# Attention and mixture of experts on one core: softmax division on stored results instead of on TensorE's way, third key block in two halves

## What was changed

The products with `pick_sums`, `normalise` and `features` go. The raw results of a stage, as they lie in `av_sb`, are stored to DRAM (`att_raw`). Once for each sequence the sums are read back as 128x64, inverted, stored, and read back broadcast to 128x512; the results are read back with features on the partitions and multiplied by the inverses (`divide`), which gives `a_T` without a transpose. For the last two sequences this is done within the first six expert steps.

The third query block of the maxima and the third key block of the scores are filled in two halves by `third_blocks`: half 0 of both, then, after a semaphore that counts half 0 done, half 1 of both. There are five fills of `mx_pair` for a stage instead of six (its buffers now alternate by the running count) and ten of `st_banks` instead of twelve. The value products of key block 2 come directly behind those of block 1.

The router's logits become 8 products of 8 output rows by 512 tokens (two times four, on four column groups), copied out and transposed in steps 4 to 6. Fills called `keep_busy`, whose results are not read, stand on TensorE before the first stage and in the first three. The first sequence's operands are loaded by group, half of them from ScalarE's queue, and VectorE normalises the second sequence before it takes the statistics of the third. The output projection is one product of whole f32 for each sequence instead of three of split parts. The splitting of the shared weights on GpSimd starts at expert step 8 instead of 0.

```diff
-OFF_DIAGONAL = [[(3, 0), (1, 3 * P)], [(2, 0)]]
-NMX = 6
-ST_PARTS = [[(0, 0)], [(3, 0), (1, P)], [(2, 0)]]
+OFF_DIAGONAL = [(3, 0), (1, 3 * P)]
+NMX = 5
+ST_PARTS = [[(0, 0)], [(3, 0), (1, P)]]
+THIRD = [(2, 0), (3, 1)]
 ...
+            def keep_busy(bank_pair, count):
+                for i in range(count):
+                    pe.matmul(bank_pair[:, i % 2, :], ident_bf[:], mask_qk[:], start=True, stop=True, skip_group_check=True)
 ...
+            def third_blocks(m, n, half):
+                w = 2 * P
+                if half == 1:
+                    pe.wait_ge(half_done, min(m + 1, GROUPS) + max(n + 1, 0))
+                if m < GROUPS:
 ...
+                    if half == 0:
+                        pair_free(m, 4)
 ...
+                    for k in range(2):
+                        j = 2 * half + k
+                        ins = pe.matmul(pair[:, k, half * w:(half + 1) * w], q_st[buf][32 * j:32 * j + 31, g, 2 * P:3 * P],
+                                        k_st[buf][32 * j:32 * j + 31, g, 0:w], start=(half == 0), stop=True, skip_group_check=True)
+                    ins.then_inc(mx_full if half else half_done, 1)
+                if n >= 0:
 ...
+                    for u in range(2):
+                        i, j = ST_NO["S", n, 8 + u], THIRD[u][half]
+                        if half == 0:
+                            pe.wait_ge(st_free, i - 2)
+                        ins = pe.matmul(st_banks[:, i % 3, half * w:(half + 1) * w], k_st[buf][32 * j:32 * j + 32, g, 2 * P:3 * P],
+                                        q_st[buf][32 * j:32 * j + 32, g, 2 * P:S], start=(half == 0), stop=True, skip_group_check=True)
+                        if half == 1:
+                            ins.then_inc(st_full, 1)
+                    if half == 0:
+                        ins.then_inc(half_done, 1)
 ...
-                if s + 1 < GROUPS:
-                    ins = pe.transpose(av_bank[0:HG * NB, TOK:TOK + P], neg_max[:, (s + 1) % NG].rearrange("p h n -> p (h n)"), ident[:])
-                if s >= 2:
-                    for k in range(NB):
-                        ins = pe.matmul(av_bank[:, k * HV:(k + 1) * HV], av_sb[s % 2][:, k * P:(k + 1) * P],
-                                        pick_sums[:].rearrange("p h c -> p (h c)"), start=(k == 0), stop=True, skip_group_check=True)
-                ins.then_inc(t_full, 1)
+                pe.transpose(av_bank[0:HG * NB, 0:P], neg_max[:, (s + 1) % NG].rearrange("p h n -> p (h n)"), ident[:]).then_inc(t_full, 1)
 ...
                     values(s - 1, 1)
-                if maxima:
-                    max_scores(s + 2, 4)
-                if scored:
-                    scores(s, (10, 11))
-                if valued:
                     values(s - 1, 2)
-                if maxima:
-                    max_scores(s + 2, 5)
-                if scored:
-                    scores(s, (8, 9))
+                third_blocks(s + 2, s, 0)
+                third_blocks(s + 2, s, 1)
 ...
-                for n in range(NT):
-                    ins = pe.matmul(st_banks[:, i % 3, n * NX:(n + 1) * NX], xnT[:, n * P:(n + 1) * P], gate[:],
-                                    start=(n == 0), stop=True, skip_group_check=True)
+                for c in range(4):
+                    ins = pe.matmul(st_banks[32 * c:32 * c + NX, i % 3, :], gate[:], xnT[:, (4 * half + c) * S:(4 * half + c + 1) * S],
+                                    start=True, stop=True, skip_group_check=True)
 ...
+            def raw_out(n):
+                sp.wait_ge(av_out, n + 1)
+                sp.dma_start(att_raw[n], av_sb[n % 2][:]).then_inc(raw_st[n % 2], 16)
+            def raw_in(b):
+                heads = att_raw[NG * b:NG * (b + 1)].rearrange("g (j c) s -> (g j) c s", c=32)
 ...
+                sp.dma_start(sums[:], heads[:, D, :]).then_inc(sums_ld, 16)
+                sp.dma_start(a_raw[b % 2][:], heads[:, 0:D, :]).then_inc(raw_ld[b % 2], 16)
 ...
+            def invert(b):
+                dve.wait_ge(sums_ld, 16 * (b + 1))
+                dve.reciprocal(sums[:], sums[:]).then_inc(inv_done, 1)
+            def divide(b):
 ...
+                dve.tensor_tensor(a_T[:], a_raw[b % 2][:], a_inv[:], ALU.mult).then_inc(att_done, 1)
 ...
-                pe.matmul(res_bank[:], wout_hi[:], a_hi[par][:], start=False, stop=False)
-                pe.matmul(res_bank[:], wout_lo[:], a_hi[par][:], start=False, stop=False)
+                pe.matmul(res_bank[:], wout[:], a_in[par][:], start=False, stop=False)
 ...
-                pe.matmul(res_bank[:], wout_hi[:], a_lo[par][:], start=False, stop=True).then_inc(res_done, 1)
```

More of the change, by code:

```diff
@@ L77, in second_misc @@
         fills += [("xT", s + EARLY)]
[L78 to L81, removed]
+    if s == 4:
+        fills += [("lg", 0)]
+    if s in (5, 6):
+        fills += [("lt", s - 5)]
     if s == 12:
@@ L91, in score_fills @@
     for s in range(-2, GROUPS):
-        scored = [("S", s, u) for u in (2, 3, 0, 1, 6, 7, 4, 5, 10, 11, 8, 9)] if s >= 0 else []
+        scored = [("S", s, u) for u in (2, 3, 0, 1, 6, 7, 4, 5, 8, 9)] if s >= 0 else []
         order += scored[0:4] + first_misc(s) + scored[4:] + second_misc(s)
@@ L192, in attention_moe_kernel @@
         av_sb = [sb(f"av_sb{i}", [P, S], F32, attn) for i in range(2)]
-        a_tok = sb("a_tok", [P, NB, E], F32, attn)
+        lgT = [sb(f"lgT{i}", [P, S], F32, attn) for i in range(2)]
+        sums = sb("sums", [P, H * S // P], F32, attn)
+        a_raw = [sb(f"a_raw{i}", [P, S], F32, attn) for i in range(2)]
+        a_inv = sb("a_inv", [P, S], F32, attn)
         a_T = sb("a_T", [P, S], F32, attn)
@@ L308, in reduced, with pair_of, first_strips_in @@
             return NMX * n + u + 1
+        def pair_of(n, u):
+            return mx_pair[(NMX * n + u) % 2]
         def loads(b):
-            return 16 * STRIPS * (b // NBUF + 1)
+            return 16 * STRIPS * (b // NBUF + (1 if b % NBUF else 0))
+        def first_strips_in(engine, c, groups):
+            hi, lo, strip = ((q_hi, q_lo, q_st), (k_hi, k_lo, k_st))[c]
+            for g in groups:
+                for r, part in enumerate((hi, hi, lo) if c == 0 else (hi, lo, hi)):
+                    engine.dma_start(strip[0][r::4, g, :].bitcast(F32), part[g::4, :].bitcast(F32)).then_inc(first_ld[g], 16)
         @block.sync
@@ L384, in _ @@
                 if s % 4 == 2 and s >= 6:
-                    attended_out((s - 6) // 4)
+                    raw_in((s - 6) // 4)
+                if s >= 2:
+                    raw_out(s - 2)
+                if s % 4 == 0 and s >= 8:
+                    inverse_out((s - 8) // 4)
+                if s % 4 == 1 and s >= 9:
+                    inverse_in((s - 9) // 4)
+                if s % 4 == 3 and s >= 11:
+                    attended_out((s - 11) // 4)
                 if s == 17:
@@ L403, in pair_rows @@
                 return t[bass.ds(start, PR), :].rearrange("(k p) e -> p k e", p=P)
+            raw_out(GROUPS - 3)
+            attended_out(B - 3)
+            inverse_out(B - 2)
+            raw_out(GROUPS - 2)
             sp.wait_ge(scattered, 16 * 2 * NT)
@@ L414, in expert_pair @@
                 sp.dma_start(xg[par][:], pair_rows(sorted_x, n + 2)).then_inc(xg_ld[par], 16)
-            with sp.Fori(0, NPAIR // 2 - 1) as i:
+            expert_pair(0, 0)
+            raw_in(B - 1)
+            expert_pair(1, 1)
+            attended_out(B - 2)
+            inverse_out(B - 1)
+            expert_pair(2, 0)
+            inverse_in(B - 1)
+            expert_pair(3, 1)
+            expert_pair(4, 0)
+            expert_pair(5, 1)
+            attended_out(B - 1)
+            with sp.Fori(3, NPAIR // 2 - 1) as i:
                 for par in range(2):
@@ L604, in _ @@
                                             y_sb[t % 2][:, k, :], None).then_inc(y_st[t % 2], 16)
-                if t == 0:
+                if t == FIRST_SPLIT:
                     pool.wait_ge(aT_st, 16 * B)
                     pool.wait_ge(w_late, 16 * 5)
-                if t % every == 0 and t // every < len(splits):
-                    hi, lo, whole = splits[t // every]
+                i, other = divmod(t - FIRST_SPLIT, 2)
+                if 0 <= i < len(splits) and not other:
+                    hi, lo, whole = splits[i]
                     pool.tensor_copy(hi, whole).then_inc(shared_high, 1)
-                    pool.wait_ge(shared_high, t // every + 1)
+                    pool.wait_ge(shared_high, i + 1)
                     pool.tensor_tensor(lo, whole, hi.bitcast(F32), ALU.subtract).then_inc(shared_split, 1)
@@ L640, in x_transposes, with router, router_tokens @@
                 ins.then_inc(st_full, 1)
-            def router():
-                i = ST_NO["lg",]
+            def router(half):
+                i = ST_NO["lg", half]
                 pe.wait_ge(gate_ld, 16)
-                pe.wait_ge(st_free, max(i - 2, used_up("xT", B - 1)))
-                for n in range(NT):
```

(103 more changed lines are left out.)

181 lines of the change are left out of this document (81 added, 100 removed).

## The computation

```python
xn = layernorm(x)                                  # (8, 512, 128)
h = xn @ W1 + b1                                   # 16 heads, 8 features for each of q, k, v
w = einsum('bhqd,bhkd->bhqk', q, k) / dk
w = w * tril - (1 - tril) * 1e6
a = einsum('bhqk,bhkd->bhqd', softmax(w), v)
attention = a.reshape(B, S, E) @ Wp + bp
logits = xn @ gate_w.T                             # (4096, 8)
topw, topi = top_k(softmax(logits), 2)             # weights divided by their sum
routed = sum over the chosen experts of topw * (silu(xn @ g.T) * (xn @ u.T)) @ d.T
shared = (silu(xn @ sg.T) * (xn @ su.T)) @ sd.T
out = x + attention + shared + routed
```

## Baseline

| | before |
|---|---|
| median of 3 runs | 644.4 us (635.38, 644.4, 1202.95) |
| profiled execution | 634.47 us, its span 632.7 us |
| TensorE busy | 554.2 us (88%) |
| VectorE busy | 431.4 us (68%) |
| ScalarE busy | 316.6 us (50%) |
| GpSimd busy | 328.5 us (52%) |
| granted TensorE clock, mean | 0.92 |
| chain of waits, by engine | TensorE 70%, VectorE 15%, issue 4%, DMA 4% |
| DMA | 53.29 MB, mean 84 GB/s |

### One profiled run, no edit

One profiled execution on the slowest core, in us unless ns is written; L12 is line 12 of the kernel. 1 busy time (PEld: TensorE's weight loads), 2 busy tenths in 40 slices (PEclk: granted clock), 3 DMA queues, 4 the chain that ended last, 5 costly groups with the idle time before them and its releaser, 6 DMA issues.

```text
span 632.7 us, 13796 instructions
## 1 busy us (share of the span) xinstructions
PE 554.2 (88%) x4470; PEld 383.8 (61%) x4501; DVE 431.4 (68%) x863; ACT 316.6 (50%) x671; POOL 328.5 (52%) x376
## 2 busy tenths in 40 slices
PE   3568899997888899999998888899999999997874
PEld 1235445673544445555554443899999999975663
DVE  5667667628668868788777775456555555568896
ACT  2005477626446657877776674333333333264542
POOL 3511573303123248787876675266666544476453
PEclk9985799959769979999988887999999999998998
DMA  4713214012002003334521011122122122334444
GB/s 113 232 51 137 94 69 163 18 53 84 1 19 93 12 18 115 132 124 157 173 77 49 31 44 43 51 67 62 54 67 66 54 64 67 107 95 132 123 127 133
DMA packets 51579, 53.29 MB, mean 84 GB/s; under 512 B 5360, under 2 KB 38992, under 8 KB 51280
## 3 DMA queue, kind: packets, MB, share of 16 engines
q1 hardware_dynamic: 47184, 43.75, 22.0%
q0 software_dynamic: 4352, 8.95, 4.2%
HBM read 20.38 MB, written 17.90 MB: 60 GB/s over the span
## 4 chain that ended last, share of the span: by engine, by line
PE 70%; DVE 15%; issue 4%; DMA 4%; ACT 3%; POOL 2%; DVEq 1%; SPq 0%; ACTq 0%; POOLq 0%
PE av_bank L752 12%; PE mx_pair L708 10%; PE av_bank L879 8%; PE st_banks L726 6%; PE mx_pair L693 5%; DVE o_sb L1468 4%; PE av_bank L766 4%; DVE neg_max_off L1306 4%; PE st_banks L890 4%; PE st_banks L654 3%; PE mx_pair L865 2%; ACT probs L1059 2%; PE mx_pair L869 2%; DMA out<-o_sb 2%; PE mx_pair L866 2%
## 5 line engine op out<-in xcount | busy, mean ns | idle before, releaser
L1059 ACT ACTIVATE probs<-st_banks 128x512 f32<-128x512 f32 (+1 forms) x384 | 181.0, 524 | 116.3 <-PE st_banks L726 113.6
L1306 DVE TENSOR_REDUCE neg_max_off<-mx_pair 128x2 f32<-128x768 f32 (+1 forms) x192 | 123.7, 686 | 48.7 <-PE mx_pair L708 48.4
L708 PEld LDWEIGHTS mx_pair<-k_st,q_st 31*128 31x128 f32 x896 | 70.1, 212 | 79.1 <-issue 49.5
L726 PE MATMUL st_banks<-q_st,k_st 32*128 32x128 f32 (+3 forms) x512 | 100.4, 426 | 11.6 <-ACT probs L1059 11.6
L603 POOL DMA_INDIRECT y_tok<-y_sb,y_rows x72 | 70.2, 975 | 75.6 <-ACT y_sb L1128 60.6
L708 PE MATMUL mx_pair<-k_st,q_st 31*128 31x128 f32 (+2 forms) x896 | 104.7, 339 | 4.2 <-DVE neg_max_off L1306 4.2
L1302 DVE TENSOR_REDUCE neg_max<-mx_pair 128x8 f32<-128x1024 f32 x64 | 78.1, 1221 | 35.6 <-PE mx_pair L708 35.3
L752 PE MATMUL av_bank<-probs,v 128*9 128x512 f32 (+3 forms) x1024 | 98.6, 486 | 1.4 <-DVE a_tok L1322 0.8
L553 POOL DMA_INDIRECT sorted_x<-xn_rows,slot_idx x64 | 63.4, 991 | 15.0 <-issue 14.6
L510 POOL TENSOR_SCALAR_AFFINE_SELECT probs<-probs 128x1024 f32<-128x1024 f32 x32 | 36.3, 1135 | 57.1 <-ACT probs L1059 57.1
L504 POOL TENSOR_SCALAR_AFFINE_SELECT probs<-probs 128x512 f32<-128x512 f32 x32 | 20.8, 650 | 86.3 <-ACT probs L1059 86.3
(11 more groups left out here) (205 smaller groups left out, 980.5 us busy)
## 6 DMA issues: line engine op xcount, KB each, us to landing
sorted_x<-zeros SPq DMA_DIRECT2D x8, 580.5 KB, 3.6
xg<-sorted_x SPq DMA_DIRECT2D x36, 129.0 KB, 2.2
q_st<-q_hi SPq DMA_DIRECT2D x16, 256.0 KB
k_st<-k_hi SPq DMA_DIRECT2D x16, 256.0 KB
picked<-y_tok SPq DMA_DIRECT2D x16, 256.0 KB, 3.7
egu_lo<-in_e_gu SPq DMA_DIRECT2D x2, 1408.0 KB, 6.9
x_all<-in_x SPq DMA_DIRECT2D x8, 256.0 KB, 4.0
q_st<-q_lo SPq DMA_DIRECT2D x8, 256.0 KB
```

The costliest lines, as they stand in the source:

```text
L708: ins = pe.matmul(mx_pair[u % 2][:, k, lo:lo + wide * P], q_st[buf][32 * j:32 * j + 31, g, qb * P:(qb + 1) * P], k_st[buf][32 * j:32 * j + ...
L726: ins = pe.matmul(st_banks[:, i % 3, lo:lo + w], k_st[buf][32 * j:32 * j + 32, g, kb * P:(kb + 1) * P], q_st[buf][32 * j:32 * j + 32, g, k ...
L1059: act.activation(dst, src, ACT.Exp, scale=SCALE).then_inc(st_free, 1)
L1306: ins = dve.tensor_reduce(neg_max_off[:, g, h:h + 2, qb - 1], mx_pair[u % 2][:, :, lo:lo + qb * P], AX.X, ALU.max, negate=True)
```

## Measured

Change in run time: -8.6%.

The changed kernel takes 584.25 us (median of 10 runs, 578.54 to 587.73); the kernel before takes 644.05 us. The ratio is 0.914, with a 95% interval of 0.908 to 0.921. That is 60 us less by the medians, 52.0 us less by the spans of the two profiled executions (632.7 and 580.7 us), and about 55 us by the ratio: the ratio is made of fast runs alone (within 1.5% of the fastest; four of the kernel before, 638 us on average), while the medians take in slow ones too.

A forecast was written before the change was run, and what follows sets the result against it. The prediction took the order of TensorE's own work to set the attention's pace. About 42 us removed, less 6 us for the added wait and 2 us more, gave net about 34 us from 635 to 644: 604 us, between 586 and 626.

The forecast's parts named there:

- what the forecast named first: Attention: removing the pick_sums products, 0.82 us a stage at full clock in the chain, saves 25 to 28 us over 31 stages.
- a wait between the halves of the third block: Attention, third block: the added wait costs an estimated 0.2 us a stage, 6 us in all.
- The router: Router: 64 passes of 10.9 us become eight wide products and eight transposes of about 4 us, saving 6 to 7 us.
- The start: Start of the kernel: the change there may give 2 to 3 us.
- The end of the attention: Last turn before the experts, from 396.59 to 399.37 us: 2.8 us leave the chain.
- Given back to waits and clock: Attention: some of TensorE's gain turns into waits for VectorE, and gaps can lower the clock; 2 us more taken off.

The follow-up runs named there:

- A second trace of the same attention: Changed kernel with one unread GpSimd subtraction of 128x512 put back in each of eight shared steps behind the attention: 589.36 us, ratio 0.918 to the kernel before.

## Review

### Why the prediction was right in direction and too small

The direction was right: forecast 604 us, measured 584.25, just under the range of 586 to 626 by the medians. Taken by the ratio of 0.914 from the 635 to 644 us that the forecast began with, it is 581 to 589 us, at the same edge. What was removed was read rightly for the most part; one cost was put with the wrong sign, and one gain was not seen.

**The main cause** is what the forecast named first: the four products in each stage that turned the raw results back to tokens. They stood in TensorE's order with 0.82 us a stage (the attention has 32), and TensorE's order is the path. With products of the same shape put back in 29 stages, and nothing else, the kernel took 613.08 us, 28.8 us more (24 us by the ratios to the kernel before), and a full-clock stage went from 8.2 to 9.0 us. The forecast had 25 to 28 us. This is nearly half of the 60 us.

**The step that failed** is "a wait between the halves of the third block, 0.2 us a stage, 6 us in all". The third query and key blocks are now filled in two halves with a semaphore between. The chain of waits shows 0.04 us there, TensorE's idle time 0.10 us, and the new arrangement as a whole was a gain: with the third block as before the kernel took 598.21 us, 14.0 us more (13 by the ratios). The forecast counted the added semaphore and took the third block for the same work in another order. It did not count the fills. With five fills of the maxima's two buffers in a stage instead of six, TensorE gets one fill further before it must wait for VectorE's reductions; in the stages in which VectorE also routes the tokens it waited 11.4 us instead of 16.3 and had 37 us at the lower clock instead of 51. Those eight stages took 90.5 us instead of 101.1. That the number of fills is the reason is read from the waits of the traces; it was not changed by itself, and 7.6 us of the difference arose earlier, where nobody looked. With this one term corrected the forecast is 604 - 6 - 14 = 584 us; that it hits the measured time is luck, since the terms below were off too, in both directions.

**The term that was missing** is the tail. The forecast had no term for the work behind the experts. The change took nothing from VectorE's sums there; it took a subtraction from GpSimd, one for each of the eight steps. With one such operation put back, its result unread, the tail went from 69.0 to 76.9 us, against 78.6 before. VectorE's sums, which read two SBUF operands, waited while GpSimd subtracted. The Trainium skill says so in "SBUF — State Buffer", section "Who interferes with whom": a VectorE instruction with two SBUF inputs contends with a GpSimd instruction that reads SBUF, and one of them blocks. The traces agree: the four sums of a step took 4.3 us with four subtractions, 3.2 us with three and 1.14 us in the last step, with none beside them. So the work of an engine that was not on the path set the length of the path.

**The router** was forecast at 6 to 7 us. With its 64 short passes put back the kernel took 592.68 us, 8.4 us more (3 us by the ratios). The two stages there were 11.5 us longer, with a granted clock of 0.77 instead of 1.00, so in its own place this term was put too low. How much of it reaches the end, 3 or 8 us or all of it, these runs can't tell.

**The start** was forecast at 2 to 3 us. The trace has the first transpose of the maxima (a "turn"; there are 32, one a stage, numbered from -1 to 30) 8.2 us earlier, and with VectorE's old order there it came 7.0 us later again and the kernel took 588.21 us, 4.0 us more (2.5 by the ratios). The fills that are never read brought the first turn 3.7 us earlier, but without them the kernel took 585.34 us, 1.1 us more, which is inside the scatter. So the lead at the start is clear, and what it is worth at the end is not.

**The end of the attention** was forecast at 2.8 us and gave about none: from the last turn to the first down product of the experts it was 32.4 us before and 31.9 after. The chain there runs over the last scatters, their landing and the load of the first rows. Only the two traces say this; it was not tried by itself.

**Given back to waits and clock** was put at 2 us, and that was too small. Turns 8 to 30 gave 13.6 us, where the products alone are 18.0. In the same stretch the products put back cost 19.6 us and the third block as before 6.1, together 25.7, so some 12 us were lost there to something else that the change brought, or because the parts overlap. A second trace of the same attention doesn't close the gap: it is 3.2 us shorter in that stretch, which adds as much to the gain and twice as much to the costs. What took these 12 us was not tried. The granted clock of that stretch was 0.89 in the changed kernel and 0.92 before (47.7 and 37.5 us at the lower level), with the same mean for the whole kernel, since the other stretches had more. VectorE stood at 17.5 of 20 us and GpSimd at 16.6 at 260 us, and GpSimd's share of the chain rose from 2% to 7%.

Put back one at a time, the six parts cost 28.8 + 8.4 + 5.1 + 1.1 + 14.0 + 4.0 = 61.4 us against the 60 of the change. That the sum fits so well is partly luck: by the ratios it is about 43 us against 55, and from turn 8 to turn 30 the parts don't add up to the whole. The products and the third block are clear of the scatter in both; the GpSimd operation is clear in the length of the tail; the router is clear in its two stages, not in the whole; the remaining two are clear at the first turn, not at the end. The removal of the feature transposes, the storing and reloading of the results, and the loads by group were not tried alone.

### What to carry to other kernels

Price work removed from the engine whose order is the path by its time in the chain of waits: 0.82 us a stage came back as 0.8 us a stage. When a change alters how many times a small ring of buffers is filled, ask how far the waiting engine gets before it blocks; here the new arrangement was worth more than twice the price that had been put on its semaphore, with the other sign. Look at GpSimd's elementwise work beside VectorE instructions that read two SBUF operands, even where no semaphore joins them.

### What the runs showed that was not expected

- Four sums of 128x128 on VectorE, 0.34 us each when undisturbed, took 3.2 us beside three of GpSimd's subtractions and 4.3 us beside four. One sum alone took up to 4.18 us, beside subtractions of 1.3 us each that followed directly on each other.
- 64 passes of 8 columns took 256 ns each at full clock and 361 ns at 1.2 GHz, 9 to 11 us for a result of 256 columns. The clock fell to 1.2 GHz 3.3 us behind the first of them in the kernel before and 4.8 us with the passes put back, though the engine counted as busy for 19.77 of 20 us in the former.
- Two traces of the same attention stand 0.3 us apart at the first turn, 0.2 at turn 8 and 3.4 at turn 30. A kernel without the unread fills, 3.7 us late at the first turn, was 1.6 us late at turn 30 by one of them and 4.9 by the other. A stretch of the chain says where time was won, not how much of it reaches the end.
